# Attention's softmax denominators from four group sums of eight key steps, instead of three of 11, 11 and 10

## The chip, the cores and the metric

One core of one Trainium2 chip runs the whole program in one launch. The metric is the device time of that core in microseconds, the median over several executions. TensorE (PE) multiplies, VectorE (DVE) and ScalarE (ACT) work elementwise, GpSimd (POOL) is nearly idle in the stretch that the change touches, and SyncE (SP) issues the DMAs.

## What is computed

One layer on an image of 256 channels and 4096 tokens: a channel norm, attention with 8 heads of 32 channels, a projection added to the input, then a token norm and a mixture of 8 experts with the best two per token. The change touches attention alone, which in the reference is:

```python
q = _l2norm(q)
k = _l2norm(k)
attn = jnp.einsum('bhsd,bhtd->bhst', q, k) * temperature[None]
attn = jax.nn.softmax(attn, axis=-1)
out = jnp.einsum('bhst,bhtd->bhsd', attn, v)
```

The softmax is computed as exponentials, their product with v, and a division by the sum of the exponentials over the keys. That sum is the denominator which the change is about.

## The kernel before, in words

The program has four phases: queries, keys and values (until about 140 us of the span), attention (until about 1251 us), a phase of projection and routing, and the experts.

Attention runs over 16 blocks (8 heads times two halves of 2048 queries; `n` in the code). A block has 32 steps (`kt`), one for every 128 keys. `m` counts the steps through all blocks. A step has two units of 1024 queries each.

- TensorE, `scores` (L562 to L574): two matmuls per unit, keys times queries, into one of three score buffers in PSUM. A unit may only start when the exponential of the unit three before it is done.
- ScalarE (L657 to L668): the exponential of a unit, from PSUM into one of six `probs` buffers (one for every step, 2048 queries wide). A step's first exponential waits until the step six before has been used by TensorE's product (`pv_done`) and by VectorE's add (`add_done`, L661).
- TensorE, `products` (L576 to L596): `probs` times v, accumulated over the 32 steps in one PSUM bank. Four matmuls, one for each 512 queries, stand side by side in four column strips of the array (`tile_position`). The trace shows each fp32 matmul of this kind as two records, so a step's products are eight records (x8).
- VectorE (L684 to L702): adds up `probs` over the steps of a group into a `group_sum` buffer. There are two such buffers, used in turn. A group's first step needs no add: the first add, one step later, takes two `probs` at once. A group's first add waits until the sum buffer is free (L693).
- TensorE, `denominators` (L598 to L606): sums one group's `group_sum` over the partitions, with a matrix of ones as weights. These are again four matmuls side by side, eight records at L603; below they are called a set. The sets of a block accumulate in the PSUM bank `ps_den`. A set waits for its group's last add; a block's first set also waits until VectorE has normalized the block before (`out_ready`, L601), since the transposed output stands in the same bank.

The rest of a block's end happens while the next block runs: ScalarE copies the denominators (`COPY_DEN_AFTER`, L509), TensorE transposes them behind step 5 and the output behind step 8 (L608 to L618), VectorE takes the reciprocal behind add 6 (`invert`, L673) and normalizes behind add 9 (`norm`, L677).

The order on TensorE is written out by hand, in iterations of three steps. With the first product belonging to the iteration before:

```python
scores(unit); scores(unit + 1); scores(unit + 2)
products(step - 1)
scores(unit + 3); scores(unit + 4); scores(unit + 5)
products(step)
products(step + 1)
```

A set of denominators is issued at the end of `products`, behind the steps that `DEN_AFTER` (L505) names. So steps 2, 5, 8, 11, 14 stand as `products(step - 1)` between two triples of scores; steps 0, 3, 6, ..., 27 as `products(step)`; steps 1, 4, ..., 10, 19, 25 as `products(step + 1)`, the last before the next iteration. Ten iterations cover 30 steps and a shorter piece the last two. The last block's last set is issued by the phase behind attention (L970), after its first projection.

Of the kernel before, what the change touches and what calls it, by code (L numbers as in the profile page):

```python
# [491 lines left out]
def attention(nc, sem, psum, ident, ones, qk_dram, shift_dram, v_sb, k_rows, q_rows, probs, group_sum, out_raw,  # L492
# [4 lines left out]
    UNITS = HALVES * KT  # L497
    NS = 3
    NP = 6
    GROUPS = [11, 11, 10]  # L500
    NG = len(GROUPS)
    NSB = HEADS * SB
    ADDS = KT - NG

    DEN_AFTER = [14, 25, 2]  # L505
    TURN_DEN_AFTER = 5
    TURN_AFTER = 8
    COPY_OUT_AFTER = 2
# [3 lines left out]

    group_of = [g for g, size in enumerate(GROUPS) for _ in range(size)]
    group_start = [sum(GROUPS[:g]) for g in range(NG)]

# [45 lines left out]
    def tensor(pe):  # L561
        def scores(unit):  # L562
            m, half = unit // HALVES, unit % HALVES
            h, s, kt = m // STEPS, m // KT % SB, m % KT
            if h > 0 and m % STEPS == 0 and half == 0:
                pe.wait_ge(head_loaded[h % 2], LOADS * ((h + 1) // 2))
            if unit >= NS:
                pe.wait_ge(exp_done, unit - NS + 1)
            for j in range(HQ // TB):
                q0 = (s * QB + half * (HQ // TB) + j) * TB  # L570
                mm = nc.tensor.matmul(ps_s[:, unit % NS, j * TB:(j + 1) * TB],  # L571
                                      k_rows[:, h % 2, kt * P:(kt + 1) * P], q_rows[:, h % 2, q0:q0 + TB],
                                      start=True, stop=True)
            mm.then_inc(s_ready, 1)  # L574

        def products(m):  # L576
            h, n, kt = m // STEPS, m // KT, m % KT
            if kt == 0 and n > 0:
                pe.wait_ge(o_copied, n)
            for j in range(QB):  # L580
                if j % (QB // HALVES) == 0:
                    pe.wait_ge(exp_done, HALVES * m + j // (QB // HALVES) + 1)
                mm = nc.tensor.matmul(ps_o[j * D:(j + 1) * D, :], v_sb[:, kt, h * D:(h + 1) * D],  # L583
                                      probs[:, m % NP, j * TB:(j + 1) * TB],
                                      start=kt == 0, stop=kt == KT - 1, tile_position=(0, j * D))
            mm.then_inc(pv_done, 1)
            if kt == DEN_AFTER[0]:
                denominators(n, 0)
            if kt == DEN_AFTER[1]:
                denominators(n, 1)  # L590
            if kt == DEN_AFTER[2] and n > 0:
                denominators(n - 1, 2)
            if kt == TURN_DEN_AFTER and n > 0:
                turn_denominators(n - 1)
            if kt == TURN_AFTER and n > 0:
                turn(n - 1)  # L596

        def denominators(n, g):  # L598
            pe.wait_ge(add_done, ADDS * n + sum(GROUPS[:g + 1]) - (g + 1))
            if g == 0 and n > 0:  # L600
                pe.wait_ge(out_ready, n)  # L601
            for j in range(QB):
                mm = nc.tensor.matmul(ps_den[j * D:(j + 1) * D, :], ones[:],  # L603
                                      group_sum[:, (NG * n + g) % 2, j * TB:(j + 1) * TB],
                                      start=g == 0, stop=g == NG - 1, tile_position=(0, j * D))
            mm.then_inc(den_done, 1)  # L606

        def turn_denominators(n):  # L608
            pe.wait_ge(den_copied, n + 1)
            for t in range(TS):  # L610
                mm = nc.tensor.transpose(ps_den[:, t * P:(t + 1) * P], den_raw[:, t * P:(t + 1) * P], ident[:])
            mm.then_inc(den_turned, 1)

        def turn(n):
            pe.wait_ge(o_copied, n + 1)
            pe.wait_ge(rden_ready, n + 1)
            for t in range(TS):
                mm = nc.tensor.transpose(ps_den[:, t * P:(t + 1) * P], out_raw[:, t * P:(t + 1) * P], ident[:])  # L618
            mm.then_inc(turned, 1)

        pe.wait_ge(consts_set, 1)
        pe.wait_ge(ident_set, 2)
        for n in range(NSB):
            unit, step = UNITS * n, KT * n
            for _ in range(KT // 3):
                scores(unit)
                scores(unit + 1)
                scores(unit + 2)
                if step > 0:
                    products(step - 1)  # L630
                scores(unit + 3)
                scores(unit + 4)
                scores(unit + 5)
                products(step)
                products(step + 1)
                unit, step = unit + 6, step + 3
            scores(unit)
            scores(unit + 1)
            products(step - 1)
            scores(unit + 2)  # L640
            scores(unit + 3)
            products(step)
        products(KT * NSB - 1)
        return (lambda: denominators(NSB - 1, 2), lambda: turn_denominators(NSB - 1), lambda: turn(NSB - 1))

    def scalar(act):
        def copy_output(n):
# [24 lines left out]
    def vector(dve):  # L672
# [31 lines left out]
        return lambda: invert(NSB - 1), lambda: norm(NSB - 1)  # L704

    return sync, tensor, scalar, vector, (s_ready, HALVES * STEPS), (pv_done, KT * NSB), o_copied, out_ready


# [35 lines left out]
def back_phase(nc, x_rows, w_proj_t, Wg, bg, W1, b1, W2, b2, qk_dram, shift_dram, tok_dram, out_dram, v_sb, k_rows,  # L744
# [13 lines left out]
    with ExitStack() as ctx:  # L758
# [8 lines left out]
        with ExitStack() as attention_only:  # L767
# [99 lines left out]
        tab_ready = sem("tab_ready")  # L867

        attn_sync, attn_tensor, attn_scalar, attn_vector, scores_done, products_done, o_copied, out_ready = attention(
            nc, sem, psum, ident, ones, qk_dram, shift_dram, v_sb, k_rows, q_rows, probs, group_sum, out_raw, den_raw,  # L870
            rden, out_all, (consts_set, ident_set))
# [707 lines left out]
```

## Time and profile before

| | us |
|---|---|
| median of 3 runs | 1826.47 |
| runs shown | 1823.24, 1826.47, 1826.50 |
| profiled execution | 1824.68 |
| its span, first to last instruction | 1822.9 |
| attention in it, first score to last product | 139.75 to 1251.32 |

The profile is of one execution, and the span is 1.8 us shorter than that execution's own time. Busy time of an engine is the union of its instructions; matmuls are pipelined and their ends are modelled, so the starts of rows on PE say more than their ends. A row of a timeline merges neighbours of the same kind, with xN the number of instructions; the time in it is from the first start to the last end. What stands in brackets is the idle time of the engine ahead of the row and what ended it.

### The profile page before, as it was taken

The page shows a single profiled execution, that of the slowest core. Times are in us where ns is not written, and L with a number is a line of the kernel's source. Part 1 is how long each engine was busy: PE and PEld are TensorE (multiplying, and loading weights), DVE is VectorE, ACT ScalarE, POOL GpSimd, SP SyncE. Part 2 cuts the span into 40 slices and gives each one's busy share as a digit, 9 for nine tenths or more (in the row PEclk, how much of TensorE's full clock was granted, in tenths as well). Part 3 has the DMA queues.
Part 4 walks back from the last instruction along what each step waited for, and adds up shares of the span by engine and source line. Part 5 has one row for each costly group of instructions (what it writes and reads, how often), then busy time and mean ns, then how long its engine had stood idle before and what let it go on. Part 6 is the DMA issues. An engine that isn't in the chain of part 4 may idle for free. (4 is left out here: it accounts for less than half of the span.)

```text
span 1822.9 us, 30487 instructions
## 1 busy us (share of the span) xinstructions
PE 1745.0 (96%) x11420; PEld 1076.1 (59%) x11421; DVE 1477.4 (81%) x1419; ACT 1331.7 (73%) x1756; POOL 237.7 (13%) x242
## 2 busy tenths in 40 slices
PE   8979999999999999999999999999749999999997
PEld 6864444444444444444444444445749999999997
DVE  6867999999999999999999999998775555455543
ACT  4548888889889888888888888884206665655543
POOL 3000000000000000000000000000004544455544
PEclk9989999999999999999999999999859999999998
DMA  3663003003002002002002002004314433344223
GB/s 111 210 223 75 3 1 67 4 1 68 3 1 65 6 1 65 6 1 62 10 1 62 9 1 82 1 1 151 126 27 114 93 64 76 79 92 92 44 44 41
DMA packets 59742, 99.56 MB, mean 55 GB/s; under 512 B 11061, under 2 KB 41525, under 8 KB 58165
## 3 DMA queue, kind: packets, MB, share of 16 engines
q1 hardware_dynamic: 45244, 78.21, 14.7%
q0 software_dynamic: 14400, 20.01, 6.7%
q8 instruction: 65, 1.06, 0.3%
q14 instruction: 33, 0.27, 0.1%
HBM read 59.75 MB, written 35.29 MB: 52 GB/s over the span
## 5 line engine op out<-in xcount | busy, mean ns | idle before, releaser
L663 ACT ACTIVATE probs<-psum 128x1024 f32<-128x1024 f32 x1024 | 967.8, 1036 | 129.7 <-PE psum L571 122.4
L698 DVE TENSOR_TENSOR group_sum<-group_sum,probs 128x2048 f32<-128x2048 f32 x416 | 953.5, 2292 | 41.9 <-ACT probs L663 1.9
L571 PE MATMUL psum<-q_rows,k_rows 128*128 128x512 f32 x2048 | 594.8, 418 | 11.0 <-POOL ident L919 10.9
L571 PEld LDWEIGHTS psum<-q_rows,k_rows 128*128 128x128 f32 x2048 | 350.7, 188 | 372.4 <-ACT probs L663 303.2
L583 PE MATMUL psum<-probs,v_tokens 128*32 128x512 f32 x4096 | 513.1, 601 | 0.0
L1439 ACT ACTIVATE h_raw<-ps_h,b_cur 128x256 f32<-128x256 f32 x296 | 122.3, 464 | 158.8 <-PE ps_h L1390 156.5
L583 PEld LDWEIGHTS psum<-probs,v_tokens 128*32 128x32 f32 x4096 | 98.8, 109 | 222.9 <-issue 169.3
L1489 DVE TENSOR_TENSOR h_parts<-h_raw,h_parts 128x512 fp32r<-128x512 f32 x148 | 102.4, 693 | 133.9 <-ACT h_parts L1444 133.9
L1344 POOL DMA_INDIRECT out<-y,s_cols x74 | 120.2, 1625 | 62.1 <-DVE y L1504 39.6
L922 POOL MEMSET dump_zero<- 128x512 f32 x1 | 0.5, 533 | 970.3 <-PE psum L571 970.3
L1390 PE MATMUL ps_h<-xt_parts,w_first 128*128 128x256 f32 x960 | 120.6, 285 | 1.9 <-DVE xt_parts L1476 1.5
L1390 PEld LDWEIGHTS ps_h<-xt_parts,w_first 128*128 128x128 f32 x960 | 118.3, 191 | 2.7 <-issue 2.7
L1402 PE MATMUL ps_y<-w_first,h_parts 128*128 128x256 f32 x960 | 118.3, 282 | 0.0
L1402 PEld LDWEIGHTS ps_y<-w_first,h_parts 128*128 128x128 f32 x960 | 114.6, 188 | 0.0
L698 DVE TENSOR_TENSOR group_sum<-probs 128x2048 f32<-128x2048 f32 x48 | 109.7, 2285 | 5.6 <-ACT probs L663 5.6
L1402 PE MATMUL ps_y<-w_parts,h_parts 128*128 128x256 f32 x816 | 100.7, 282 | 0.0
L1390 PE MATMUL ps_h<-xt_parts,w_parts 128*128 128x256 f32 x816 | 100.7, 282 | 0.0
L1444 ACT ACTIVATE h_parts<-h_raw 128x512 fp32r<-128x512 f32 x148 | 93.6, 632 | 7.6
L1390 PEld LDWEIGHTS ps_h<-xt_parts,w_parts 128*128 128x128 f32 x816 | 99.1, 188 | 0.0
L1402 PEld LDWEIGHTS ps_y<-w_parts,h_parts 128*128 128x128 f32 x816 | 97.6, 189 | 0.0
L1500 DVE TENSOR_TENSOR y_bias<-ps_y,b_all 128x512 f32<-128x512 f32 x37 | 25.5, 690 | 82.0 <-PE ps_y L1402 82.0
L1322 POOL DMA_INDIRECT x_slots<-tok,g_cols x74 | 75.8, 1024 | 42.3 <-POOL g_cols L1330 30.7
(170 smaller groups left out, 1043.2 us busy)
## 6 DMA issues: line engine op xcount, KB each, us to landing
qk_parts<-parts SPq DMA_DIRECT2D x32, 512.0 KB, 3.4
w_raw<-W SPq DMA_DIRECT2D x16, 1024.0 KB, 5.7
k_rows<-qk_parts SPq DMA_DIRECT2D x21, 512.0 KB
q_rows<-qk_parts SPq DMA_DIRECT2D x7, 1024.0 KB
x_blk<-x SPq DMA_DIRECT2D x8, 512.0 KB, 3.7
x_blk<-x_rows SPq DMA_DIRECT2D x8, 512.0 KB, 5.2
out<-x_res SPq DMA_DIRECT2D x8, 512.0 KB, 3.3
tok<-x_tok SPq DMA_DIRECT2D x8, 512.0 KB, 3.6
```

Of the source, the lines that this page charges most:

```text
L571: mm = nc.tensor.matmul(ps_s[:, unit % NS, j * TB:(j + 1) * TB], k_rows[:, h % 2, kt * P:(kt + 1) * P], q_rows[:, h % 2, q0:q0 + TB], star ...
L583: mm = nc.tensor.matmul(ps_o[j * D:(j + 1) * D, :], v_sb[:, kt, h * D:(h + 1) * D], probs[:, m % NP, j * TB:(j + 1) * TB], start=kt == 0, ...
L663: nc.scalar.activation(probs[:, m % NP, half * HQ:(half + 1) * HQ], ps_s[:, unit % NS], ACT.Exp).then_inc(exp_done, 1)
L698: nc.vector.tensor_tensor(group_sum[:, (NG * n + g) % 2], first, probs[:, m % NP], ALU.add).then_inc(add_done, 1)
L1322: nc.gpsimd.indirect_dma_start(out=x_slots[:, c], out_offset=None, in_=tok_dram[:, :], in_offset=bass.IndirectOffsetOnAxis(ap=columns[:, c ...
L1344: nc.gpsimd.indirect_dma_start(out=acc_dram[:, :], out_offset=bass.IndirectOffsetOnAxis(ap=s_cols[:, c:c + 1], axis=0), in_=y[:, c], in_of ...
L1390: mm = nc.tensor.matmul(ps_h[:, jb, k], w1[u][:, a, c, j * P:(j + 1) * P], xt[:, b, c], start=n == 0, stop=n == CC * len(TERMS) - 1)
L1402: mm = nc.tensor.matmul(ps_y[:, s], h[:, a, j, s * P:(s + 1) * P], w2[u][:, b, j], start=j == 0 and n == 0 and s == 0, stop=j == HJ - 1 an ...
L1439: last = nc.scalar.activation(h_raw[:, jb % 2, k], ps_h[:, jb, k], ACT.Gelu, bias=b1_cur[:, u, j:j + 1])
L1444: nc.scalar.activation(h[:, HIGH, jb * PAIR:(jb + 1) * PAIR], h_raw[:, jb % 2], ACT.Copy).then_inc(h_high, 1)
L1489: nc.vector.tensor_tensor(h[:, LOW, jb * PAIR:(jb + 1) * PAIR], h_raw[:, jb % 2], h[:, HIGH, jb * PAIR:(jb + 1) * PAIR].bitcast(F32), ALU. ...
L1500: nc.vector.tensor_tensor(y_bias[:], ps_y[:], b2_all[:, bass.ds(e, 1)].to_broadcast([P, CH, C]), ALU.add).then_inc(bias_added, 1)
```

## The change

The groups become four of eight steps. The sets are issued behind steps 10, 19 and 27 of the block and step 2 of the next one, instead of behind 14, 25 and 2. `ADDS`, the number of adds per block, is `KT - NG` and so falls from 29 to 28.

```diff
-    GROUPS = [11, 11, 10]
+    GROUPS = [8, 8, 8, 8]
...
-    DEN_AFTER = [14, 25, 2]
+    DEN_AFTER = [10, 19, 27, 2]
...
             if kt == DEN_AFTER[1]:
                 denominators(n, 1)
-            if kt == DEN_AFTER[2] and n > 0:
-                denominators(n - 1, 2)
+            if kt == DEN_AFTER[2]:
+                denominators(n, 2)
+            if kt == DEN_AFTER[3] and n > 0:
+                denominators(n - 1, 3)
...
-        return (lambda: denominators(NSB - 1, 2), lambda: turn_denominators(NSB - 1), lambda: turn(NSB - 1))
+        return (lambda: denominators(NSB - 1, NG - 1), lambda: turn_denominators(NSB - 1), lambda: turn(NSB - 1))
```

## Rows read from the trace of the kernel before

**Rows 1.** The page, part 1: busy us (share of the span) xinstructions.

```profile
PE 1745.0 (96%) x11420; PEld 1076.1 (59%) x11421; DVE 1477.4 (81%) x1419; ACT 1331.7 (73%) x1756; POOL 237.7 (13%) x242
```

**Rows 2.** Busy times by window: all of attention, and block 6 alone.

```profile
core 0: us, PE busy (x) PEld busy (x) DVE busy (x) ACT busy (x) POOL busy (x), PEclk, DMA share, GB/s
139.75:1251.32 1111.57, 1111.49 (x6641) 473.45 (x6641) 1064.69 (x493) 980.76 (x1055) 0.53 (x1) 1.00 0.10 24
555.56:624.97 69.41, 69.41 (x421) 29.59 (x417) 66.91 (x32) 61.28 (x67) 0.00 (x0) 1.00 0.21 46
```

**Rows 3.** PE's timeline (start us, us): the first scores of blocks 1 and 15.

```profile
208.57 0.73 PE L571 MATMUL psum<-q_rows,k_rows 128*128 128x512 f32 x2
...
1180.18 0.50 PE L571 MATMUL psum<-q_rows,k_rows 128*128 128x512 f32 x1
```

**Rows 4.** PE's timeline in block 6, steps 9 to 27.

```profile
579.71 1.93 PE L583 MATMUL psum<-probs,v_tokens 128*32 128x512 f32 x16
...
584.14 1.91 PE L571 MATMUL psum<-q_rows,k_rows 128*128 128x512 f32 x6
...
587.83 1.65 PE L571 MATMUL psum<-q_rows,k_rows 128*128 128x512 f32 x6
...
590.30 1.04 PE L603 MATMUL psum<-group_sum,ones 128*32 128x512 f32 x8
591.27 1.65 PE L571 MATMUL psum<-q_rows,k_rows 128*128 128x512 f32 x6
...
594.71 1.67 PE L571 MATMUL psum<-q_rows,k_rows 128*128 128x512 f32 x6
...
601.00 1.66 PE L571 MATMUL psum<-q_rows,k_rows 128*128 128x512 f32 x6
...
607.28 1.65 PE L571 MATMUL psum<-q_rows,k_rows 128*128 128x512 f32 x6
...
613.45 1.04 PE L603 MATMUL psum<-group_sum,ones 128*32 128x512 f32 x8
614.42 1.64 PE L571 MATMUL psum<-q_rows,k_rows 128*128 128x512 f32 x6
```

**Rows 5.** ACT's timeline in block 6: exponentials from steps 1, 9, 24 and 27.

```profile
559.61 2.89 ACT L663 ACTIVATE probs<-psum 128x1024 f32<-128x1024 f32 x3
...
575.98 5.75 ACT L663 ACTIVATE probs<-psum 128x1024 f32<-128x1024 f32 x6 [0.66 <-PE psum L571]
...
608.13 5.61 ACT L663 ACTIVATE probs<-psum 128x1024 f32<-128x1024 f32 x6 [0.68 <-PE psum L571]
615.27 5.60 ACT L663 ACTIVATE probs<-psum 128x1024 f32<-128x1024 f32 x6 [1.54 <-PE psum L571]
```

**Rows 6.** DVE's timeline in block 6.

```profile
561.39 2.28 DVE L698 TENSOR_TENSOR group_sum<-probs 128x2048 f32<-128x2048 f32 x1
...
575.57 0.25 DVE L675 RECIPROCAL rden<-psum 128x16 f32<-128x16 f32 x1
575.76 7.09 DVE L698 TENSOR_TENSOR group_sum<-group_sum,probs 128x2048 f32<-128x2048 f32 x3
582.76 0.69 DVE L680 TENSOR_TENSOR out_all<-psum,rden 128x512 f32<-128x512 f32 x1
...
587.96 21.46 DVE L698 TENSOR_TENSOR group_sum<-group_sum,probs 128x2048 f32<-128x2048 f32 x9
...
630.72 2.28 DVE L698 TENSOR_TENSOR group_sum<-probs 128x2048 f32<-128x2048 f32 x1
```

**Rows 7.** Source line L663, idle time ahead of the exponentials until: releaser, us, times.

```profile
  PE psum L571: 122.4, 209
...
  DVE group_sum L698: 6.3, 13
```

**Rows 8.** The same view of L603, ahead of the sets of denominators.

```profile
  DVE group_sum L698: 4.8, 14
```

**Rows 9.** PE's timeline at attention's end: the last set.

```profile
1255.37 1.07 PE L603 MATMUL psum<-group_sum,ones 128*32 128x512 f32 x8 [0.41 <-DVE group_sum L698]
```

## Prediction, made before the changed kernel was run

> **What bounds the kernel now.** I read the page's shares first, then one stretch in busy times, then the timelines of TensorE, VectorE and ScalarE in one middle block of queries, and last the two waits that the change touches. "Block" is one pass over 32 key steps; attention has 16, and the change acts in each.
>
> The page says that TensorE is busy for 96% of the span, VectorE 81%, ScalarE 73% [rows 1]. That mixes phases. Cut out alone, the attention stretch is 1111.57 us long, TensorE works in all of it, VectorE in 1064.69 (96%), ScalarE in 980.76 (88%), at a granted clock of 1.00, the level of 2.4 GHz [rows 2]. Two engines look full, and the change gives work to one and takes work from the other, so everything hangs on which of them paces a block.
>
> The period answers it. From the first score of block 1 to that of block 15 are 1180.18 - 208.57 = 971.61 us, 69.40 us a block [rows 3]. Inside a block TensorE repeats an iteration of three steps, and its length depends only on what the code puts into it [rows 4]: 601.00 to 607.28 is a plain one (6.28 us); 607.28 to 614.42 holds the set of denominators behind step 25 (7.14); 587.83 to 594.71 holds the one behind step 14 (6.88). A set thus lengthens the block by **0.86 us** behind step 25 and by **0.60 us** behind step 14. The difference of 0.26 has a visible cause: the six scores that follow step 14's set take 1.65 us, against 1.91 where none precedes them [rows 4]. There the last pair of scores must wait for an exponential anyway, and the set uses up that wait. Behind step 25 nothing is given back: ScalarE's wait for scores grows from 0.68 to 1.54 us, by the same 0.86 [rows 5].
>
> VectorE runs beside this. From add 1 of one block to add 1 of the next are 630.72 - 561.39 = 69.33 us [rows 6], with almost no pause, so it only just keeps up. But it holds nobody up. The closest buffer is the one for step 26: its exponential, the fifth of the six from 608.13 (rows of three and of six give one every 0.91 us, each 5.61 - 5 x 0.91 = 1.06 long), starts at about 611.8 [rows 5]; it needs add 20, the eighth of the nine from 587.96, one every 2.39 us, which ended at about 607.0 [rows 6]. That is 4.8 us to spare. ScalarE's recorded waits for VectorE are 13, together 6.3 us over 16 blocks [rows 7], and the waits ahead of the sets of denominators 14, together 4.8 [rows 8].
>
> **The change part by part.**
> - *One add fewer per block* (28, not 29). VectorE saves 2.29 us a block [rows 6]. With 4.8 us of spare ahead of its tightest consumer this brings the end no nearer: I cost it at nothing. If all the recorded waits for VectorE [rows 7, 8] were real stalls, it would give back 6.3 + 4.8 = 11.1 us; that is the bound on the favourable side.
> - *One set more per block, and three of four in new places.* Before: behind step 14 (0.60), behind 25 (0.86) and behind step 2 of the next block. The last stays, in the same kind of place as step 14 (first product of an iteration, with scores still to come in it): 0.60. After: behind 10, 19, 27 and 2. Steps 10 and 19 are, like 25, the last product of an iteration: 0.86 each, read directly. Step 27 is the middle one, between two products that run as one merged row, as at 579.71 [rows 4]; the trace shows no set there. Bounds: 0.60, if something behind it gives back as behind step 14, and 1.04, the length of a set's own row [rows 4]. I take 0.86, since the next scores are those of the following iteration, as behind step 25. Sum: (3 x 0.86 + 0.60) - (2 x 0.60 + 0.86) = 3.18 - 2.06 = **+1.12 us a block**, 16 x 1.12 = **+17.9 us**.
> - *The wait for the previous block's normalization moves from step 14 to step 10.* The first set of a block may not overwrite the denominator bank before VectorE's normalization behind add 9. Behind it in TensorE's queue stand the next iteration's scores, and ScalarE waits for those. In the trace of before that normalization ends at 582.76 + 0.69 = 583.45 [rows 6]; the set behind step 10 would be ready at 579.71 + 2 x 0.86 = 581.43 [rows 4], 2.0 us too soon. So the cost depends on VectorE being earlier. It is: its 28 adds leave some 3.5 us of idle time in a block of 70.5 (69.33 - 2.29 = 67.0 of work), so it catches up with the exponentials. Add 1 then starts when its exponential ends, at 559.61 + 1.06 = 560.67 [rows 5], rather than at 561.39 [rows 6]. Add 7 is over 6 x 2.39 + 0.19 (the reciprocal at 575.57: the next add starts so much later, as the rows at 575.57 and 575.76 show) + 2.29 later, at 577.5. Step 8 opens a group and needs no add, and step 9's exponential ends at 575.98 + 0.91 + 1.06 = 577.95 [rows 5]; add 9 and the 0.69 us normalization end at about 580.9. That is 0.5 us ahead of 581.43, so I cost this wait at nothing. Bounds: nothing, and 2.0 us in 15 blocks, 30 us.
> - *Waits for the adds themselves.* Each set comes three or four steps after its group's last add, as before, with VectorE earlier. The two sum buffers come free at steps 10, 19, 27 and 2, ahead of their next first adds at 17, 25, 1 and 9. Both cost nothing: six to seven steps of 2.2 us cover them.
> - *The end of attention.* The last set waits 0.41 us for the last add now [rows 9]; an earlier VectorE removes part of it. I take 0.2 us off.
>
> No DMA, and nothing on SP's or POOL's queue, is moved. Sum: +17.9 - 0.2 = +17.7 us on the profiled execution's 1824.68, which is 1842.4. That execution stands 1.8 us under the median of the runs shown; on the median of 1826.47 the forecast is **1844 us**, 1.0% slower.
>
> **The rivals.**
> 1. *VectorE paces attention* (the other side: faster). For it: 96% busy, and a cycle of 69.33 us beside a period of 69.40 [rows 2, 3, 6]. By this each block would shorten by the removed add, 2.29 us, 36.7 in all: 1790. Against it: the 4.8 us of spare, and an iteration whose length follows TensorE's own contents. It decides where an exponential starts as soon as the add that frees its buffer ends; at 611.8 it would have to be at 607.0. The Trainium skill (Perfetto Trace Analysis, Identifying the Most-Contended Engine) reads the bound from occupancy, but for TensorE from the share of its peak and its weight-load time instead of its matmul time. By that rule VectorE, 66.91 us of a 69.41 us block, would be the engine to relieve and TensorE, at 29.59 us of weight loads [rows 2], would have room; the trace disagrees as far as a set's 0.60 and 0.86 us in the iteration go.
> 2. *TensorE's extra set is mostly hidden, or VectorE's waits go.* All four sets at 0.60: 2.40 - 2.06 = 0.34 a block, +5.4, 1832. Or all recorded waits for VectorE vanish: 17.7 - 11.1 = +6.6, 1833. Against it: 0.86 behind step 25 stands in the trace, and the waits are not where the period is made.
> 3. *The normalization holds up step 10's set.* It decides if VectorE reaches add 9 over 0.5 us later than worked out above. At full price +30: 1874. Against it: a wait that lengthens the block gives VectorE the time to catch up, so a few tenths a block is the more likely form: 0.4 x 15 = +6, 1850.
> 4. *The change leaves the count of adds or sets as it was:* 1826. The diff's loops give 28 adds and 4 sets, so this has almost no chance.
>
> **How the numbers follow.** The forecast with its own sizes has 0.83, rival 1 0.04, rival 2 0.07, rival 3 0.05, rival 4 0.01. The range goes from rival 2's 1832 to the sum with all three new sets at 1.04 (3 x 1.04 + 0.60 - 2.06 = 1.66, 16 x 1.66 = +26.6): 1853. It takes in rival 3's likely form and leaves out rivals 1 and 4 and the full price of 3. A measurement of this kernel can tell about 0.2% (3.7 us) from no change; faster by more than that is rival 1, 0.04; within it rival 4 and the rest of rival 2, 0.03; slower 0.93.
>
> **What would show it.** In the changed kernel's TensorE timeline: iterations of 7.14 around steps 19 and 27, a little more around step 10 (that one holds a transposition too), 6.28 where step 14's set was, a period of 70.5 us; VectorE idle for over 3 us a block; no wait ahead of the set behind step 10. A period under 69.4 would make VectorE the bound and this wrong; an iteration of over 8 us around step 10 would be the normalization's wait.

## The result, and the profile after

The changed kernel takes 1842.76 us (median of four runs, 1841.98 to 1843.66) against 1825.68 for the kernel before (its three runs above and one of 1824.90): ratio 1.0095, 95% interval 1.0082 to 1.0108. It is slower by 17 us, as forecast (1844). Two single slow executions further down, one of the kernel before (4003.75 us) and one of mixed (9406.37 us), are left out of the ratios.

The time lies where it was looked for, in the period of a block. TensorE's timeline of the changed kernel, the first scores of blocks 1 and 15:

```profile
210.44 0.72 PE L571 MATMUL psum<-q_rows,k_rows 128*128 128x512 f32 x2
...
1197.91 0.50 PE L571 MATMUL psum<-q_rows,k_rows 128*128 128x512 f32 x1
```

That is (1197.91 - 210.44) / 14 = 70.53 us a block, against 69.40 [rows 3]. The same timeline inside block 6 (which starts at 563.11) shows the sets behind steps 10, 19 and 27, at L605 in this kernel:

```profile
582.73 1.66 PE L571 MATMUL psum<-q_rows,k_rows 128*128 128x512 f32 x6
...
589.03 1.04 PE L605 MATMUL psum<-group_sum,ones 128*32 128x512 f32 x8
590.01 1.65 PE L571 MATMUL psum<-q_rows,k_rows 128*128 128x512 f32 x6
...
596.29 1.65 PE L571 MATMUL psum<-q_rows,k_rows 128*128 128x512 f32 x6
...
602.57 1.66 PE L571 MATMUL psum<-q_rows,k_rows 128*128 128x512 f32 x6
...
608.72 1.04 PE L605 MATMUL psum<-group_sum,ones 128*32 128x512 f32 x8
609.70 1.66 PE L571 MATMUL psum<-q_rows,k_rows 128*128 128x512 f32 x6
...
622.25 1.65 PE L571 MATMUL psum<-q_rows,k_rows 128*128 128x512 f32 x6
...
627.56 1.04 PE L605 MATMUL psum<-group_sum,ones 128*32 128x512 f32 x8
...
629.39 1.20 PE L571 MATMUL psum<-q_rows,k_rows 128*128 128x512 f32 x4
```

Read from one iteration's first score to the next: 7.28 us with the set behind step 10 (582.73 to 590.01, a transposition in it), 6.28 where step 14's set was (590.01 to 596.29), 7.13 with step 19's (602.57 to 609.70), 7.14 with step 27's (622.25 to 629.39). No row of the sets carries a wait. VectorE's timeline of the same block has pauses now, each ended by an exponential:

```profile
568.25 2.29 DVE L700 TENSOR_TENSOR group_sum<-probs 128x2048 f32<-128x2048 f32 x1 [1.50 <-ACT probs L665]
...
582.63 2.29 DVE L700 TENSOR_TENSOR group_sum<-group_sum,probs 128x2048 f32<-128x2048 f32 x1
585.54 2.29 DVE L700 TENSOR_TENSOR group_sum<-probs 128x2048 f32<-128x2048 f32 x1 [0.61 <-ACT probs L665]
587.75 0.68 DVE L682 TENSOR_TENSOR out_all<-psum,rden 128x512 f32<-128x512 f32 x1
...
620.62 2.29 DVE L700 TENSOR_TENSOR group_sum<-probs 128x2048 f32<-128x2048 f32 x1 [0.96 <-ACT probs L665]
```

The normalization ends at 587.75 + 0.68 = 588.43, 0.6 us ahead of the set at 589.03. The view of line L700 sums up the pauses, 3.8 us a block over 16 blocks:

```profile
its engine sat idle before it (us, times) until:
  ACT probs L665: 60.2, 81
```

### The profile page after: what moved, and what is told of

It reads as the page before. It is cut to its first block and busy times, and to the rows that moved or that the text cites. A ratio compares the mean times of both kernels' runs of the same rounds, so it can differ in the third digit from the quotient of the medians.

```text
span 1841.3 us, 30711 instructions
## 1 busy us (share of the span) xinstructions
PE 1762.9 (96%) x11548; PEld 1078.7 (59%) x11549; DVE 1445.3 (78%) x1403; ACT 1330.3 (72%) x1756; POOL 240.5 (13%) x242
## 5 line engine op out<-in xcount | busy, mean ns | idle before, releaser
L700 DVE TENSOR_TENSOR group_sum<-group_sum,probs 128x2048 f32<-128x2048 f32 x384 | 880.1, 2292 | 41.3 <-ACT probs L665 5.5
L700 DVE TENSOR_TENSOR group_sum<-probs 128x2048 f32<-128x2048 f32 x64 | 146.7, 2292 | 54.7 <-ACT probs L665 54.7
```

Of the source, the lines that this page charges most:

```text
L700: nc.vector.tensor_tensor(group_sum[:, (NG * n + g) % 2], first, probs[:, m % NP], ALU.add).then_inc(add_done, 1)
```

## The experiments

Times are medians. The first four kernels ran beside a kernel before of 1825.32 us, the other four beside one of 1824.43. A ratio is estimated from all runs of the two kernels, with its 95% interval in brackets, and need not be the quotient of the two medians.

**The set alone, without VectorE's part (set_twice).**

```diff
             if kt == DEN_AFTER[0]:
+                denominators(n, 0, False)
                 denominators(n, 0)
...
+                                      start=g == 0, stop=g == NG - 1 or not counted, tile_position=(0, j * D))
+            if counted:
+                mm.then_inc(den_done, 1)
```

> The kernel before with the set behind step 14 issued twice in a row (the second overwrites the first, so the sums are the same); VectorE's 29 adds stay. If TensorE's contents pace a block, its period grows from 69.40 by one set of 0.86 to 70.26 us, +13.8 us in all, although VectorE has not a single instruction more or less. If VectorE paces attention (cycle 69.33 us), the period stays at 69.3 to 69.4 and the time within 3 us of before.

Measured: 1838.93 us, ratio 1.0078 (1.0063 to 1.0093), +13.6 us. Block 6 lasts 70.24 us in the view by windows, with VectorE as busy as in the kernel before [rows 2]:

```profile
559.94:630.18 70.24, 70.24 (x428) 29.85 (x425) 66.94 (x32) 61.27 (x67) 0.00 (x0) 1.00 0.21 46
```

Four matmuls that compute nothing new and concern no other engine cost 0.85 us a block (13.6 / 16). VectorE's cycle does not make the period.

**VectorE's part alone, without the set (short_add).**

```diff
-                nc.vector.tensor_tensor(group_sum[:, (NG * n + g) % 2], first, probs[:, m % NP], ALU.add
+                cols = slice(0, 64 if kt == 16 else QB * TB)
+                nc.vector.tensor_tensor(group_sum[:, (NG * n + g) % 2, cols], first[:, cols],
+                                        probs[:, m % NP, cols], ALU.add).then_inc(add_done, 1)
```

> The kernel before with one of a block's 29 adds, that of step 16, cut to 64 of 2048 columns, so that VectorE saves nearly what the change saves it (about 2.2 us a block) with three sets where they were; the denominators of the other columns lack that step. If TensorE's contents pace a block: period 69.40, no change within 3 us, and VectorE idle for some 2 us a block. If VectorE paces it: about 67.2 us a block, 35 us faster. If the waits recorded for VectorE were real stalls: up to 11 us faster.

Measured: 1824.57 us, ratio 0.9996 (0.9986 to 1.0005): no change. By windows, block 6 lasts as long as before, with 2.0 us less of VectorE's work than in rows 2:

```profile
555.96:625.39 69.43, 69.43 (x420) 29.55 (x417) 64.94 (x32) 61.24 (x67) 0.00 (x0) 1.00 0.21 46
```

So what the change gives VectorE is worth nothing here. Of the 11.1 us of recorded waits for it, the 6.3 ahead of the exponentials [rows 7] fell to 1.5, and no time was gained. Those ahead of the sets [rows 8] stayed, so this run does not take them away. The views of L663 and L603 in short_add, idle time until releaser, us, times:

```profile
  DVE group_sum L699: 1.5, 1
...
  issue: 24.3, 81
  DVE group_sum L699: 4.2, 14
```

Those 14 are 0.30 us long in the mean, like the 81 gaps there that end without a wait (24.3 / 81 = 0.30; "issue" is such a gap): they show no stall. The two runs take the change apart: one part costs, the other does not pay.

**All four sets between the triples of scores (four_between).**

```diff
-    DEN_AFTER = [10, 19, 27, 2]
+    DEN_AFTER = [11, 20, 26, 2]
```

> The changed kernel with its four sets behind steps 11, 20, 26 and 2, all of them between the two triples of scores of an iteration. If a set costs 0.60 us there and 0.86 elsewhere: period 69.40 - 2.06 + 4 x 0.60 = 69.74 us, +5.4 us over the kernel before and 12.5 under the changed one. If the place does not matter (0.86 each): 70.5 to 70.8, no better than the changed kernel.

Measured: 1829.81 us, ratio 1.0029 (1.0019 to 1.0040), 4.5 us over the kernel before. TensorE's timeline, the first scores of blocks 6 and 7, gives a period of 69.80:

```profile
556.73 0.50 PE L571 MATMUL psum<-q_rows,k_rows 128*128 128x512 f32 x1
...
626.53 0.50 PE L571 MATMUL psum<-q_rows,k_rows 128*128 128x512 f32 x1
```

Of the 1.13 us that the change adds to a block, 0.73 thus go away with better places. The 0.40 left (69.80 - 69.40) are one set more at 0.60, less the 0.26 that the middle set gains by its move from step 25; 0.60 - 0.26 is 0.34.

**The kernel before with its middle set moved likewise (three_between).**

```diff
-    DEN_AFTER = [14, 25, 2]
+    DEN_AFTER = [14, 26, 2]
```

> The kernel before with its middle set behind step 26 instead of 25, so that all three stand between triples of scores. If a set's place decides: period 69.40 - 0.26 = 69.14 us, 4.2 us faster. VectorE's cycle of 69.33 us is then the longer one, so its adds fall 0.19 us further behind with each block, about 3 us by the end, of 4.8 us to spare: it should not take over within 16 blocks, though some tenths a block may come back. If VectorE paces attention already: no change.

Measured: 1825.42 us, ratio 1.0001 (0.9992 to 1.0010). The gain did not come, though the place works as expected. TensorE's timeline, the first scores of blocks 1, 9, 10 and 15, then a row of block 9 and one of attention's end:

```profile
208.67 0.50 PE L571 MATMUL psum<-q_rows,k_rows 128*128 128x512 f32 x1
...
761.92 0.72 PE L571 MATMUL psum<-q_rows,k_rows 128*128 128x512 f32 x2
...
784.56 0.63 PE L618 MATMUL psum<-ident,out_raw 128*128 128x128 f32 x4 [0.39 <-DVE rden L675]
...
831.50 0.50 PE L571 MATMUL psum<-q_rows,k_rows 128*128 128x512 f32 x1
...
1178.12 0.50 PE L571 MATMUL psum<-q_rows,k_rows 128*128 128x512 f32 x1
...
1255.33 1.06 PE L603 MATMUL psum<-group_sum,ones 128*32 128x512 f32 x8 [2.51 <-DVE group_sum L698]
```

Blocks 1 to 8 take (761.92 - 208.67) / 8 = 69.16 us. From block 9 on the transposition of the output behind step 8 waits for VectorE's reciprocal behind add 6, and blocks 10 to 14 take (1178.12 - 831.50) / 5 = 69.32, VectorE's own cycle [rows 6]. There the idle time ahead of the transposition is too short to stand in a row, but the iteration that holds it takes 6.55 to 6.61 us in blocks 10 to 15, against 6.41 to 6.44 in blocks 1 to 8. What was gained up to there is given back in front of the last set: it waits 2.51 us for the last add, against 0.41 [rows 9], and starts when it did before, at 1255.3. The expectation that VectorE would not take over within 16 blocks was wrong: it was reckoned from the wrong consumer.

**The wait at that transposition, or VectorE's work as a whole? (turn_later)**

```diff
-    DEN_AFTER = [14, 25, 2]
+    DEN_AFTER = [17, 26, 2]
-    TURN_AFTER = 8
+    TURN_AFTER = 11
-    NORM_AFTER = 9
+    NORM_AFTER = 12
```

> The kernel before with sets behind 17, 26 and 2, the transposition of the output behind step 11 instead of 8 and the normalization behind add 12 instead of 9, so that VectorE may fall a further 6 us behind before the transposition waits for its reciprocal. If that wait alone ate the gain of the set moved to step 26: no iteration above 6.88, period 69.14 throughout, 3 to 4 us faster than before. If VectorE's work as a whole sets the end: period 69.14 longer than in the run with the set moved alone, but the last add ends at 1255.3 as in the kernel before, and the time is within 1.5 us of it.

Measured: 1824.21 us, ratio 1.0003 (0.9994 to 1.0013). TensorE's last set in attention:

```profile
1254.25 1.94 PE L603 MATMUL psum<-group_sum,ones 128*32 128x512 f32 x8 [3.44 <-DVE group_sum L698]
```

With the wait moved out of the way TensorE gets further ahead, and stands 3.44 us in front of the last set. That set starts 1.1 us earlier in the span than before, as attention does (its first score is at 138.79, not 139.75): VectorE's chain of adds is as long as it was. (The row is 1.94 us long, against 1.06, as the granted clock is 0.50 there.) The kernel before thus has two engines within 0.1 us a block of each other, and relieving either one alone gains nothing.

**Both relieved a little (mixed).** The lists are kept by block; two blocks of 16 have four groups.

```diff
-    GROUPS = [11, 11, 10]
+    GROUPS = [[8, 8, 8, 8] if n in (8, 15) else [11, 11, 10] for n in range(NSB)]
...
-    DEN_AFTER = [14, 25, 2]
+    DEN_AFTER = [[11, 20, 26] if len(GROUPS[n]) == 4 else [14, 26] for n in range(NSB)]
+    LAST_AFTER = 2
```

> Three groups as before with sets behind 14, 26 and 2, but in blocks 8 and 15 four groups of eight with sets behind 11, 20, 26 and 2: VectorE loses two adds over all of attention, TensorE gains two sets of 0.60 us. If both engines' work decides, each in turn: period 69.14 in the blocks of three groups, 69.74 in the two others, and the last set some 2.5 to 3 us earlier than 1255.4: 1823, 2.5 to 3 us under the kernel before. If only one of the two engines paced attention, either 0 or a change of its own size: TensorE alone 16 x 0.26 - 2 x 0.60 = 3.0 faster as well, VectorE alone 2 x 2.4 = 4.8 faster.

Measured: 1821.76 us, ratio 0.9985 (0.9976 to 0.9994): 2.7 us faster than the kernel before, and so, by the two ratios, some 20 under the changed one. TensorE's timeline, the first scores of blocks 1, 8 and 9, and the last set:

```profile
209.47 0.50 PE L572 MATMUL psum<-q_rows,k_rows 128*128 128x512 f32 x1
...
693.53 0.50 PE L572 MATMUL psum<-q_rows,k_rows 128*128 128x512 f32 x1
...
763.25 0.50 PE L572 MATMUL psum<-q_rows,k_rows 128*128 128x512 f32 x1
...
1253.43 1.06 PE L602 MATMUL psum<-group_sum,ones 128*32 128x512 f32 x8
```

Blocks of three groups take (693.53 - 209.47) / 7 = 69.15 us, the first of four groups 69.72, and the last set has no wait. The time alone does not tell this from TensorE pacing alone, which would give 3.0 us; three_between and turn_later do, where relieving TensorE alone gave nothing.

**The normalization's wait, made to happen (norm_later).**

```diff
-    NORM_AFTER = 9
+    NORM_AFTER = 10
```

> The changed kernel with VectorE's normalization behind add 10 instead of add 9, to measure the wait that the set behind step 10 came close to. In the changed kernel's block 6 add 9 starts at 585.54; add 10 would end at 590.2 and the normalization at 590.8, against 589.03, where the set starts now. If the set's place in front of the next scores makes that wait count in full: 1.8 us in 15 blocks, period 72.3, 27 us over the changed kernel. If scores issued ahead hide it: period 70.5, no change.

Measured: 1874.42 us, ratio 1.0270 (1.0254 to 1.0287). By the two ratios that is 1.75% of 1825, 32 us, over the changed kernel: more than the 27 expected. In TensorE's timeline of block 5 the set behind step 10 waits, and what follows is slow as well:

```profile
517.95 1.66 PE L571 MATMUL psum<-q_rows,k_rows 128*128 128x512 f32 x6
...
526.20 1.06 PE L605 MATMUL psum<-group_sum,ones 128*32 128x512 f32 x8 [1.76 <-DVE out_all L682]
527.20 2.48 PE L571 MATMUL psum<-q_rows,k_rows 128*128 128x512 f32 x6
529.61 1.81 PE L583 MATMUL psum<-probs,v_tokens 128*32 128x512 f32 x8
...
534.79 1.66 PE L571 MATMUL psum<-q_rows,k_rows 128*128 128x512 f32 x6
```

Every block from 1 on has the wait. It lengthens the iteration from 7.28 to 9.24 us (9.25 from 517.95 to 527.20), 1.96 us in 15 blocks, 29.4 in all. In blocks 5 and 12 the next iteration is 7.59 us long (527.20 to 534.79) instead of 6.28, another 2.6. The sum is 32.0 us. The scores behind the set are not hidden by anything: the wait counts in full.

**VectorE clearly the longer one (two_groups).**

```diff
-    GROUPS = [11, 11, 10]
+    GROUPS = [16, 16]
...
-    DEN_AFTER = [14, 25, 2]
+    DEN_AFTER = [20, 2]
```

> The kernel before with two groups of 16 steps, sets behind 20 and 2, 30 adds. TensorE's contents fall to 69.40 - 2.06 + 1.20 = 68.54 us a block, VectorE's cycle grows by 2.58 (28 adds in a chain of 2.39 and two after a pause of 2.20, for 26 and three) to 71.9. If VectorE paces a block as soon as its cycle is the longer: period 71.9 from the second or third block on, 38 to 42 us slower. If TensorE's contents alone pace it: 14 us faster.

Measured: 1866.45 us, ratio 1.0230 (1.0213 to 1.0246), +42.0 us, at the upper edge of what was expected. TensorE's timeline, the first scores of blocks 2 and 15, and a set behind step 2 in between:

```profile
276.30 0.50 PE L571 MATMUL psum<-q_rows,k_rows 128*128 128x512 f32 x1
...
647.97 1.94 PE L601 MATMUL psum<-group_sum,ones 128*32 128x512 f32 x8 [2.52 <-DVE group_sum L696]
...
1213.06 0.73 PE L571 MATMUL psum<-q_rows,k_rows 128*128 128x512 f32 x2
```

The period is (1213.06 - 276.30) / 13 = 72.06 us, against a cycle of 71.9 worked out from VectorE's adds. Here, with one set fewer and one add more, what rival 1 says holds: VectorE paces, and waits for exponentials no longer than in the kernel before (7.5 us in all, 5 times, in both). TensorE's waits for it stand in front of the sets behind step 2, up to 2.58 us, and in eight blocks, of 0.93 to 0.95 us, in front of the output's transposition.

## Why the prediction was right, and where it was not

TensorE's timeline of the kernel before in block 6, the iteration of steps 8 to 10 with the output's transposition (L618):

```profile
575.14 1.66 PE L571 MATMUL psum<-q_rows,k_rows 128*128 128x512 f32 x6
...
577.72 0.66 PE L618 MATMUL psum<-ident,out_raw 128*128 128x128 f32 x4
...
581.56 1.66 PE L571 MATMUL psum<-q_rows,k_rows 128*128 128x512 f32 x6
```

And its weight loads (PEld) for the last pair of scores in a second triple that has no set ahead of it:

```profile
604.76 0.30 PEld L571 LDWEIGHTS psum<-q_rows,k_rows 128*128 128x128 f32 x2 [0.40 <-ACT probs L663]
```

And VectorE's add 9 in block 6 of norm_later:

```profile
594.53 2.29 DVE L700 TENSOR_TENSOR group_sum<-probs 128x2048 f32<-128x2048 f32 x1 [0.57 <-ACT probs L665]
```

- *Which engine paces a block.* TensorE, as forecast; set_twice and short_add show it from both sides. By the rule of the Trainium skill (Perfetto Trace Analysis, Identifying the Most-Contended Engine) as the prediction applied it, with TensorE judged by its weight loads alone, VectorE came first and short_add would have been the fruitful change; it gained nothing.
- *What a set costs.* 0.86 us behind steps 10 (7.28, against 581.56 - 575.14 = 6.42 for that iteration without a set), 19 and 27, and no change behind 2. Step 27, for which the kernel before had no row, costs what was taken. The cause given for the lower price behind step 14 stands in the row at 604.76: where no set precedes, the last pair of scores waits for ScalarE's exponential. The sum of 1.12 us a block compares with 70.53 - 69.40 = 1.13.
- *The normalization's wait.* It stayed away, with 0.6 us left where 0.5 was worked out. That a wait at this place counts in full is shown by norm_later: 1.96 us of iteration for a wait of 1.76. That this comes near the 2.0 us a block of the prediction is chance: the 2.0 stood for a VectorE that had not caught up, norm_later's wait comes of a normalization one add later. Whether rival 3 would have shrunk to a few tenths a block, because a longer block lets VectorE catch up, no run shows: in norm_later it has caught up already and idles 0.57 us ahead of add 9, for its exponential (the row at 594.53).
- *The end of attention.* The 0.41 us of waiting in front of the last set [rows 9] went away altogether; 0.2 had been taken.
- *The step that failed* is the spare of VectorE, "4.8 us of spare ahead of its tightest consumer". The `probs` buffers are not its tightest consumer. The transposition behind step 8 waits for the reciprocal behind add 6. In block 6 of the kernel before that ends at 575.57 + 0.25 = 575.82 [rows 6], and the transposition starts at 577.72: 1.9 us to spare, not 4.8. So the transposition comes first when VectorE falls behind: three_between shows it in block 9. The error did no harm to the forecast, since the change gives VectorE less to do; it did spoil the expectation for three_between. Rival 1's point of decision was put in the wrong place for the same reason.

The account closes. From the first score of block 1 to the last set the kernel before takes 1255.37 - 208.57 = 1046.80 us [rows 3, 9]. The changed kernel takes up to this row of its TensorE timeline:

```profile
1273.79 1.06 PE L605 MATMUL psum<-group_sum,ones 128*32 128x512 f32 x8
```

That is 1273.79 - 210.44 = 1063.35 us, 16.55 more; 15 blocks at 1.13 less the 0.41 make 16.54.

## What to carry to other kernels

Where two engines are full, look at what the length of the repeated stretch follows: if it changes with one engine's own contents, that engine paces it, and work moved onto it lengthens the stretch: 0.85 us a block in set_twice, with VectorE busy for 95% of the block beside it. The same instruction can have two prices, 0.60 and 0.86 us here, by whether it stands in front of a wait that would have come anyway. Before trusting an engine's spare, go through all that waits for it, not only the buffer with the most traffic, and where two engines are as close as here (69.40 and 69.33 us), expect the other to take over as soon as the first is relieved.

## What the hardware showed that was not expected

In norm_later the same wait of 1.76 us on TensorE passed without a trace in 13 of 15 blocks, and in two it was followed by a stretch at the lower clock level. Busy times by window, with the wait in block 5, twice behind it, and behind the wait in block 6 (the granted clock, PEclk, stands between POOL's busy time and the last two columns, those of the DMAs):

```profile
core 0: us, PE busy (x) PEld busy (x) DVE busy (x) ACT busy (x) POOL busy (x), PEclk, DMA share, GB/s
524.00:527.00 3.00, 1.24 (x14) 0.19 (x8) 3.00 (x3) 0.55 (x1) 0.00 (x0) 1.00 0.00 0
528.00:531.00 3.00, 3.00 (x12) 0.97 (x11) 1.20 (x2) 2.86 (x3) 0.00 (x0) 0.50 0.00 0
532.00:535.00 3.00, 3.00 (x22) 1.11 (x21) 2.18 (x2) 2.85 (x3) 0.00 (x0) 1.00 0.02 5
602.00:605.00 3.00, 3.00 (x16) 1.29 (x15) 1.23 (x2) 3.00 (x4) 0.00 (x0) 1.00 0.09 22
```

After the wait in block 5 the granted clock is 0.50, the level of 1.2 GHz, and by 532 it is back at 1.00; after the one in block 6 it stays at 1.00. The six scores behind the wait took 2.48 us instead of 1.65 and the iteration 1.3 us more. In two_groups seven of the 15 waits ahead of the sets behind step 2, those of 1.95 to 2.58 us in blocks 2, 3, 5, 7, 11, 13 and 15, went with such a stretch, while waits of 2.53 and 2.19 us in blocks 9 and 10 did not. In the same columns, behind the wait in its block 7:

```profile
648.00:650.00 2.00, 2.00 (x9) 0.34 (x9) 2.00 (x1) 0.00 (x0) 0.00 (x0) 0.50 0.00 0
```

In the kernel before, the changed kernel, set_twice, short_add, four_between and mixed no row of TensorE's matmuls carries a wait from block 1 to attention's last product, and the granted clock stays at 1.00 there. A wait in TensorE's queue can thus be followed by more loss than its own length, and not each time. What sets the blocks with the lower level apart from the others was not tried and stays open.
